# Cross-attention and expert FFN on one core: the first and the last groups of the attention stage reordered, and the gate's softmax split at its half

### Which function is being tuned?

```python
q = einsum('bsd,ed->bse', layernorm(x), Wq) + bq
k = einsum('bsd,ed->bse', ctx, Wk) + bk
v = einsum('bsd,ed->bse', ctx, Wv) + bv
x = x + einsum('bqk,bkd->bqd', softmax(q @ k^T), v)
...
n = layernorm(x)
probs = softmax(einsum('BTC,CE->BTE', n, gate_w), axis=-1)
top_p, top_idx = top_k(transpose(probs, (0, 2, 1)), cap)      # cap = 2 * T / E
h = gelu(einsum('BElC,ECH->BElH', take(n, top_idx), w1))
y = einsum('BElH,EHC->BElC', h, w2) * top_p[..., None]
out = x + scatter_add(y at top_idx)
```

### What does the change do?

`ones_set`: the memset of `onesb` moves to the head of POOL's program, and PE runs 28 fp16 matmuls on it before it waits for the first keys. ACT loads its table with an exponential of a constant ahead of `keys`. The folded keys go to two banks and are copied by halves, and the bias product goes to a fourth bank. The integers that the search needs (`step_bits`) are made by DVE after the statistics of group 2 and not ahead of those of group 0. The tiles of group 6 go to `bank[0..2]` and `wide[0]`, those of group 7 to `wide[1..3]` and `bank[3]`; both groups signal and are added in halves of two tiles (`add_late`). Three warming transposes become one in groups 4 and 5, and group 6 has one as well. The last two tiles no longer get their variance from DVE's statistics (`last_stats`) but from ACT's squares, as all others. The gate's softmax is split 16 and 16; the first part's maximum stands in group 5 of the loop in place of group 6, and its exponential ahead of the last copy of turned weights on ACT. The low bits (`lower`) are taken inside `bisect`.

```diff
         consts = sem("consts")
+        ones_set = sem("ones_set")
         bits_set = sem("bits_set")
...
-        N_CONST = 15
...
-        REST = 2
+        N_CONST = 14
...
+        HALF = NC // 2
...
-            return bank[i] if g == NG - 1 else wide[:, i]
+            if g == NG - 2:
+                return bank[i] if i < 3 else wide[:, 0]
+            if g == NG - 1:
+                return wide[:, i + 1] if i < 3 else bank[3]
+            return wide[:, i]
...
         def _(pool):
+            pool.memset(onesb[:], 1.0).then_inc(ones_set, 1)
             pool.memset(identf[:], 0.0).then_inc(bits_set, 1)
...
                                pattern=[[1, P]], channel_multiplier=-1).then_inc(consts, 1)
-            pool.memset(onesb[:], 1.0).then_inc(consts, 1)
             pool.memset(floor_[:], 0).then_inc(consts, 1)
...
             n = 0
-            for lo, hi in ((0, NC - 3 * GT), (NC - 3 * GT, NC - 2 * GT), (NC - 2 * GT, NC - GT)):
+            for lo, hi in ((0, HALF), (HALF, NC - 2 * GT), (NC - 2 * GT, NC - GT), (NC - GT, NC)):
                 n += 1
...
                 factors(lo, hi, n)
-            pool.wait_ge(squared, NC - REST)
-            pool.tensor_scalar(ve2[:, NC - GT:NC - REST], ss2[:, NC - GT:NC - REST], EPS, None, ALU.add).then_inc(var2, 1)
-            pool.wait_ge(stats1, 2 * NG + 2)
-            pool.tensor_scalar(ve2[:, NC - REST:NC], mv1[:, GT - REST:GT, 1], EPS, None, ALU.add).then_inc(var2, 1)
-            factors(NC - GT, NC, n + 2)
...
+            act.wait_ge(consts, N_CONST)
+            act.activation(warm[:], neghalf[:, 0:1], ACT.Exp)
...
             def keys():
...
             def folded_keys():
-                act.wait_ge(folded, 4)
-                act.activation(qk[:, :, :, 0:S], wide[:, 0].rearrange("p (k b s) -> p k b s", k=KC, b=B),
-                               ACT.Copy).then_inc(qk_ready, 1)
-                act.wait_ge(folded, 5)
-                act.activation(qk_bias[:].rearrange("p b s -> p (b s)"), wide[:, 1, 0:B * S], ACT.Copy).then_inc(qk_bias_ready, 1)
+                for k in range(KC):
+                    act.wait_ge(folded, 4 + k)
+                    act.activation(qk[:, k, :, 0:S], wide[:, k, 0:B * S].rearrange("p (b s) -> p b s", b=B),
+                                   ACT.Copy).then_inc(qk_ready, 1)
+                act.wait_ge(folded, 6)
+                act.activation(qk_bias[:].rearrange("p b s -> p (b s)"), wide[:, 3, 0:B * S], ACT.Copy).then_inc(qk_bias_ready, 1)
             def folded_values():
-                act.wait_ge(folded, 6)
+                act.wait_ge(folded, 7)
                 act.activation(wvT[:, :, C:CX], wide[:, 2, 16:16 + KC * EX].rearrange("p (k s) -> p k s", k=KC),
...
                 src = (wide[:, 0], bank[2])[q]
-                act.wait_ge(folded, 7 + q)
+                act.wait_ge(folded, 8 + q)
                 act.activation(v_sb[:, 2 * q], src[0:S, 0:VX], ACT.Copy).then_inc(v_ready, 1)
...
                 wait_count(act, squared, GT * g)
-                for i in range(GT - (REST if g == NG - 1 else 0)):
+                for i in range(GT):
                     act.wait_ge(x1_ready, GT * g + i + 1)
...
                     values(1)
-            copy_turned(NG - 1)
-            for g in range(NG - 3, NG):
-                squares(g)
...
-            gate_exp(0, NC - 3 * GT, 0)
-            gate_exp(NC - 3 * GT, NC, 1)
+            gate_exp(0, HALF, 0)
+            copy_turned(NG - 1)
+            for g in range(NG - 3, NG):
+                squares(g)
+            gate_exp(HALF, NC, 1)
...
+            pe.wait_ge(ones_set, 1)
+            for _ in range(28):
+                pe.matmul(bank[2][:, 0:P], onesb[:], onesb[:], start=True, stop=True)
             pe.wait_ge(kv_loaded, 32)
...
                     for k in range(KC):
-                        t = pe.matmul(wide[:, 0, m * 256:(m + 1) * 256], wq_sb[:, k, m * P:(m + 1) * P], kT[:, k, :],
+                        t = pe.matmul(wide[:, m, 0:B * S], wq_sb[:, k, m * P:(m + 1) * P], kT[:, k, :],
                                       start=(k == 0), stop=(k == KC - 1))
-                t.then_inc(folded, 1)
+                    t.then_inc(folded, 1)
                 for k in range(KC):
-                    t = pe.matmul(wide[:, 1, 0:B * S], bq_sb[:, k:k + 1].to_broadcast([P, P]), kT[:, k, :],
+                    t = pe.matmul(wide[:, 3, 0:B * S], bq_sb[:, k:k + 1].to_broadcast([P, P]), kT[:, k, :],
                                   start=(k == 0), stop=(k == KC - 1))
...
                 pe.wait_ge(prbT_ready, g + 1)
-                if g == NG - 1:
+                if g == NG - 2:
                     pe.wait_ge(score_ready, NG)
                     pe.wait_ge(extra_ready, NG)
+                elif g == NG - 1:
+                    pe.wait_ge(x1_ready, GT * (NG - 2))
+                    pe.wait_ge(prbT_ready, NG)
                 else:
...
                 for i in range(GT):
+                    if g == NG - 2 and i == 3:
+                        pe.wait_ge(x1_ready, GT * g - GT + 1)
                     t = pe.matmul(attended_bank(g, i)[:, 0:VX], prbT[g % 2][:, i * P:(i + 1) * P], v_sb[:, g // GB, :],
                                   start=True, stop=True)
-                    if g == NG - 1 and i == GT - REST - 1:
+                    if g >= NG - 2 and i == GT // 2 - 1:
                         t.then_inc(attended, 1)
...
             pe.wait_ge(gate_ready, KC)
-            pe.wait_ge(qk_ready, 1)
+            pe.wait_ge(qk_ready, KC)
             scores(0)
...
                     values(1)
-                elif g < NG - 1:
+                elif g < NG - 2:
                     if g == 2:
                         pe.wait_ge(v_ready, 4)
-                    keep_warm(bank[2], 3)
+                    keep_warm(bank[2], 3 if g < 4 else 1)
                 if g == 0:
...
                                   ALU.subtract).then_inc(gate_ready, 1)
-            dve.wait_ge(consts, N_CONST)
-            for r in range(ROUNDS):
-                dve.tensor_scalar(step_wide[:, r], step_wide[:, r], BITS - RB * (r + 1), None,
-                                  ALU.logical_shift_left).then_inc(bits_ready, 1)
-            dve.wait_ge(bits_ready, ROUNDS)
-            dve.tensor_copy(step_bits[:], step_wide[:]).then_inc(bits_ready, 1)
...
             def tile_stats(g):
...
-            def add_last():
-                g, n = NG - 1, GT - REST
-                dve.wait_ge(extra_ready, NG)
+            def add_late(g):
+                n, late = GT // 2, g - (NG - 2)
+                dve.wait_ge(extra_ready, g + 1)
                 dve.wait_ge(x1_ready, GT * g)
                 for h in range(2):
-                    dve.wait_ge(attended, NG + h)
+                    dve.wait_ge(attended, g + late + h + 1)
                     for i in range(h * n, (h + 1) * n):
-                        dve.reciprocal(rinv[:, i:i + 1], bank[i][:, CX:VX]).then_inc(rinv_ready, 1)
+                        dve.reciprocal(rinv[:, i:i + 1], attended_bank(g, i)[:, CX:VX]).then_inc(rinv_ready, 1)
                     for i in range(h * n, (h + 1) * n):
-                        dve.wait_ge(rinv_ready, g + i + 1)
+                        dve.wait_ge(rinv_ready, NG - 2 + GT * late + i + 1)
                         residual(g, i)
...
-            def last_stats():
-                dve.wait_ge(x1_ready, NC)
-                dve.wait_ge(var1, NG)
-                dve.wait_ge(stats1, 2 * NG)
-                keep_wait(dve, dve_passed)
-                for i in range(GT - REST, GT):
-                    t = dve.bn_stats(st1[:, i, :], xcols(NG - 1)[:, i, :])
-                t.then_inc(stats1, 1)
-                dve.wait_ge(stats1, 2 * NG + 1)
-                for i in range(GT - REST, GT):
-                    t = dve.bn_aggr(mv1[:, i, :], st1[:, i, :])
-                t.then_inc(stats1, 1)
...
             variance(2)
+            dve.wait_ge(consts, N_CONST)
+            for r in range(ROUNDS):
+                dve.tensor_scalar(step_wide[:, r], step_wide[:, r], BITS - RB * (r + 1), None,
+                                  ALU.logical_shift_left).then_inc(bits_ready, 1)
+            dve.wait_ge(bits_ready, ROUNDS)
+            dve.tensor_copy(step_bits[:], step_wide[:]).then_inc(bits_ready, 1)
             tile_stats(3)
             variance(3)
-            for g in range(NG - 1):
-                if g + 2 < NG:
-                    scale_scores(g + 2)
-                    row_max(g + 2)
+            for g in range(NG - 2):
+                scale_scores(g + 2)
+                row_max(g + 2)
                 if g + 4 < NG:
                     tile_stats(g + 4)
+                if g == NG - 3:
+                    dve.wait_ge(rstd2, 1)
+                    below_max(0, HALF, 0)
                 invert_sums(g)
...
                     variance(g + 4)
-                if g == NG - 2:
-                    dve.wait_ge(rstd2, 1)
-                    below_max(0, NC - 3 * GT, 0)
```

(21 more changed lines are left out.)

### What does the profiler show before the change?

One profiled execution on the slowest core, in us unless ns is written; L12 is line 12 of the kernel. 1 busy time (PEld: TensorE's weight loads), 2 busy tenths in 40 slices (PEclk: granted clock), 3 DMA queues, 4 the chain that ended last, 5 costly groups with the idle time before them and its releaser, 6 DMA issues.

```text
span 503.6 us, 9489 instructions
## 1 busy us (share of the span) xinstructions
PE 460.6 (91%) x3204; PEld 412.2 (82%) x3204; DVE 309.9 (62%) x825; ACT 211.5 (42%) x517; POOL 189.0 (38%) x175
## 2 busy tenths in 40 slices
PE   6999455568999999999999999999999999999992
PEld 5888344467999899989998999899989989999992
DVE  3787788877457545754665475557555664665450
ACT  1568498002244425524442354245424533452331
POOL 3322400051083518143722554174518252813332
PEclk9999655569999999999999999999999999999998
DMA  8963844023242615171517243433525171503131
GB/s 291 360 217 124 294 172 173 1 53 110 93 76 55 171 48 85 32 208 34 83 16 203 53 75 78 130 66 62 149 59 85 43 208 27 79 22 43 21 43 21
DMA packets 35666, 52.44 MB, mean 104 GB/s; under 512 B 3009, under 2 KB 28994, under 8 KB 35138
## 3 DMA queue, kind: packets, MB, share of 16 engines
q1 hardware_dynamic: 22400, 34.37, 20.5%
q0 software_dynamic: 12288, 17.08, 19.6%
q10 hardware_dynamic: 962, 0.80, 0.5%
HBM read 35.17 MB, written 16.92 MB: 103 GB/s over the span
## 4 chain that ended last, share of the span: by engine, by line
PE 77%; DVE 8%; issue 1%; POOL 1%; ACT 0%; DVEq 0%; POOLq 0%
PE wide L865 36%; PE bank L856 35%; PE bank L698 3%; DVE over L1124 2%; DVE floor L1137 1%; PE bank L831 1%; DVE cand L1119 1%; DVE reached L1131 1%; PE bank L815 1%; PE bank L902 1%; PE wide L698 1%; POOL out_dram L491 1%; PE bank L865 1%; DVE w1lo L1289 1%; DVE x_all L1024 0%
## 5 line engine op out<-in xcount | busy, mean ns | idle before, releaser
L865 PE MATMUL wide<-w2hi,hhi 128*128 128x256 f32 x504 | 145.4, 289 | 0.0
L491 POOL DMA_INDIRECT out_dram<-ysb,sidx x64 | 102.2, 1596 | 111.5 <-ACT ysb L651 95.1
L865 PE MATMUL wide<-w2hi,hlo 128*128 128x256 f32 x504 | 142.5, 283 | 0.0
L865 PE MATMUL wide<-w2lo,hhi 128*128 128x256 f32 x504 | 142.1, 282 | 0.0
L638 ACT ACTIVATE hraw<-bank 128x512 f32<-128x512 f32 (+1 forms) x136 | 77.6, 571 | 127.7 <-PE bank L856 124.6
L483 POOL DMA_INDIRECT xg<-xn_rows,gidx x64 | 65.2, 1018 | 156.8 <-issue 89.4
L1281 DVE CAST hhi<-hraw 128x512 fp32r<-128x512 f32 (+1 forms) x136 | 57.9, 426 | 86.9 <-ACT hraw L638 82.3
L865 PEld LDWEIGHTS wide<-w2hi,hhi 128*128 128x128 f32 x504 | 95.3, 189 | 3.7
L865 PEld LDWEIGHTS wide<-w2lo,hhi 128*128 128x128 f32 x504 | 95.1, 189 | 3.4
L865 PEld LDWEIGHTS wide<-w2hi,hlo 128*128 128x128 f32 x504 | 94.9, 188 | 0.0
L1283 DVE TENSOR_TENSOR hlo<-hraw,hhi 128x512 fp32r<-128x512 f32 (+1 forms) x136 | 90.4, 665 | 4.7
(11 more groups left out here) (175 smaller groups left out, 466.4 us busy)
## 6 DMA issues: line engine op xcount, KB each, us to landing
raw<-in_w_dram SPq DMA_DIRECT2D x16, 1024.0 KB
xn_rows<-x_all SPq DMA_DIRECT2D x4, 1060.0 KB, 4.0
raw<-in_x_turned_dram SPq DMA_DIRECT2D x8, 512.0 KB, 8.7
x_all<-in_x_dram SPq DMA_DIRECT2D x8, 512.0 KB, 9.7
out_dram<-x_all SPq DMA_DIRECT2D x8, 512.0 KB, 3.4
xg<-xn_rows,gidx POOLq DMA_INDIRECT x64
out_dram<-ysb,sidx POOLq DMA_INDIRECT x64
ctxT<-in_ctx_turned_dram ACTq DMA_DIRECT2D x1, 256.0 KB, 3.4
```

The source lines that it names most:

```text
L491: pool.indirect_dma_start(out=out_rows, out_offset=at, in_=ysb[g][:, i, :], in_offset=None, compute_op=ALU.add).then_inc(rows_added, 16)
L865: t = pe.matmul(y_tile(g, i, last), hh[s % 4][:, at:at + P], w[:, j, :], start=(j == 0 and m == 0 and (alone or i % 2 == 0)), stop=(j == H ...
```

### What were the times without the change?

| | before |
|---|---|
| median of 3 runs | 505.44 us (503.3 to 505.83) |
| profiled execution | 505.29 us |
| its span | 503.6 us |
| PE busy | 460.6 us (91%) |
| DVE busy | 309.9 us (62%) |
| ACT busy | 211.5 us (42%) |
| POOL busy | 189.0 us (38%) |
| granted PE clock, 0 to 52 us | 1.00 |
| granted PE clock, 56 to 100 us | 0.50 |

### What was predicted before the run?

The prediction took attention's end to be bound by a chain through PE, DVE and POOL: 3.4 us there, about 0.3 from transposes, 0.1 to 0.2 lost to the softmax, 0.1 returned; 505.4 - 3.5 = 501.9 us, range 499.6 to 504.4.

### Did it help?

The edit saved 0.68% of the run time.

The changed kernel takes 501.84 us (median of 11 runs, 498.61 to 502.23), the kernel before 505.27 us (11 runs beside them, 501.98 to 505.83). The ratio is 0.9932 with a 95% interval of 0.9909 to 0.9955, that is 3.4 us less (2.3 to 4.6). A second round on another occasion gave 500.28 against 505.05 us, ratio 0.9935 (0.9906 to 0.9964), 3.3 us by the ratio. The times of both kernels stand in groups about 1.7 us apart (near 498.5, 500.3 and 502.0 after; near 501.6, 503.4 and 505.3 before), so a median jumps from group to group.

A forecast was written before the change was run, and what follows sets the result against it.

The forecast's parts named there:

- At the start nothing is won: Start, up to the first scores: PE has no idle time, so split key copies, earlier table load and warming matmuls gain nothing.
- The attention's end: Groups 5 to 7 up to the last factors: group 6 attended at once, factors near 58.9 against 62.3, 3.4 us less.
- Four halves of 1.1 us: DVE's residuals of groups 6 and 7: four halves of about 1.1 us each, from near 52.3 to near 56.8.
- ACT's squares would end last: End of attention: ACT's twelve squares, 0.5 us apart, end near 57.6, after DVE's halves near 56.8; POOL's sum and power follow.
- The warming transposes left out: PE in groups 4 and 5: two warming transposes less, 0.16 us each, bring about 0.3 us more.
- The later step bits, absorbed: DVE in group 2: the moved step bits cost about 0.9 us, which a later wait should absorb.
- A second softmax part of 16 tiles for 12: Gate's softmax: the larger second part costs 0.1 to 0.2 us; the low bits taken aside return 0.1.
- All that follows only shifts: Search and experts: they should only shift, as the clock is already 0.50 there.
- The feared way to a slower kernel: Experts' stage: PE, idle from about 55 us, regains full clock later, costing over 3.5 us: 507 us; chance of slower 0.06.

### Why was the prediction right in time, and where a step of it missed?

The main cause of the measured gain is the reordered end of attention. From the start of group 5's attend to the start of the search it took 16.55 us before (48.27 to 64.82) and takes 13.77 after (45.85 to 59.62), 2.78 us less. With everything of the change but the 28 matmuls at the start, this stretch was 13.77 us as well, and the search began 3.50 us earlier than before: 2.78 here, 0.43 from fewer warming transposes in the middle and 0.29 at the start. That kernel's ratio to the kernel before was 0.994 (0.9912 to 0.9969), 3.0 us, where the whole change gained 3.4 and 3.3 us in its two rounds.

Of the 2.78 us, 1.12 belong to the banks. Before, PE could not attend the second last group (group 6) until DVE had emptied the banks it shared, a wait of 1.27 us. With that group put back into the shared banks, and PE kept busy through the wait by ten warming transposes, the stretch was 14.89 us. The other 1.66 us come from the rest of the reordering together: the gate's maximum moved from ahead of group 6's residuals into a stretch in which DVE waited for PE (its idle time there went from 1.38 to 0.32 us), signals for every two tiles of group 6, variances from ACT's squares and the other split of the softmax. Of these only the variances were measured alone, 0.2 us; how the rest divides is not shown.

**The forecast of 501.9 us, 3.5 us less: measured 501.84 us.** The number is in part luck. The two profiled executions differ by 5.0 us, as a gain at the start of nearly 2 us came on top of a gain at the end that was smaller than forecast. The ratios give 3.4 and 3.3 us, and why the average holds less than the traced pair is open: both kernels' times stand in groups 1.7 us apart, and the pair is of unlike groups.

**"At the start nothing is won": this step failed.** The forecast held that matmuls ahead of the first load shorten nothing, as the first scores follow the keys' products on PE without a gap. The row was read rightly, but that PE is busy without a gap says nothing of its pace. The profile's clock column reads 1.00 there, and the forecast put nothing for a faster pace of these products (3.75 us for eight fp32 matmuls of 256 columns, 469 ns each). They ran at about half of full pace: after the change the same eight take 1.97 us, 246 ns each. The Trainium skill, "TensorE: Matmul & The Clock Gate", "What's actually happening", says that the array's clock is cold, at 1.2 GHz, until it has been busy for a while, and then is 2.4 GHz; by that rule the first products run at half pace unless something ran ahead of them, and the durations here agree. The first scores then started 3.75 us sooner (10.41 for 14.16), of which 1.84 us reached DVE's first scaled scores, as DVE still had the statistics of group 1 to make, for which x came late; at the attend of group 0 it was 1.98. Taking out the 28 matmuls alone put the keys' products back to 3.75 us and the search 1.7 us later in the trace, but the time, 501.85 us, can't be told from that of the changed kernel. Adding them alone to the kernel before gained 1.5 us on the average of the nine executions below 510 us (ratio 0.997, 0.9944 to 0.9997); the two others took 531 and 532 us.

**The attention's end, 3.4 us with the variances, up to the last factors: right in mechanism, somewhat less.** The forecast had group 6 attended at once in banks of its own and DVE running through. This brought 2.94 us: 2.72 up to the last residual and 0.22 on the way to the factors. Four halves of 1.1 us were forecast; they take from 50.02 to 54.54, 4.5 us. The forecast that ACT's squares would end last held: the last ended at 55.50, which is 9.65 us behind the start of group 5's attend, where the forecast's 57.6 was 9.3 behind it. POOL then took 1.45 us for 1.34. These two make up most of what is missing. What the forecast had not seen is the second thing that the banks of their own do. When group 6 was put back into the shared banks, the granted clock fell to 0.50 within PE's gap of 1.38 us and both attends took 3.8 us, so the search began 3.9 us later; with the gap filled by warming transposes the clock stayed at 1.00 and it was only 1.3 us later, 1.1 of it from group 5's attend on. Each is one traced execution. The kernel before had a like wait of 1.27 us, and there the clock fell only near 55 us, in the midst of the last attend (3.22 us for eight matmuls). It cost little: DVE had group 6's residuals to make until 57.50 and took up the first tiles of group 7 at 57.58.

**The warming transposes left out, 0.3 us: 0.44 from the attend of group 0 to that of group 5.** Right, but the sum counted two transposes of 0.16 us where two are gone in each of two groups. Three took 0.49 us and one takes 0.27, which is 0.22 us less in each group, and the steps from attend to attend are shorter by just that in groups 4 and 5 and by nothing in groups 1 to 3.

**The later step bits, absorbed: right.** DVE makes them at 18.91 us, and the attend of group 1 comes 1.98 us earlier, as that of group 0 does.

**A second softmax part of 16 tiles for 12, 0.1 to 0.2 us, with 0.1 back for the low bits: 0.16 lost on balance.** Nearly right.

**All that follows only shifts: right.** From the cast of the keys to the end it is 438.8 us before and 439.0 after. The feared way to a slower kernel was a later return of the full clock in the experts' stage. The return did come later behind the cast, 47.6 us (at 107.2) for 41.3 before (at 106.1), but before the clock fell once more, from 109.5 to 113 us, and on balance nothing was lost.

Open: what sets the groups of 1.7 us. How soon PE runs at full pace at the start is hardly it: in the two traces in which the 28 matmuls brought it only past 8 us, the attend of group 0 starts at 21.66 and 21.77 us, in the two of the changed kernel at 21.64 and 21.50. The return of the clock after the search may be a part. From cast to end it took 437.0 and 438.1 us in the two traces in which the clock came back 42.0 and 43.5 us behind the cast and stayed, and 438.7 to 439.0 in the six in which it came back after more than 47 us or fell once more. No execution of the lowest group of either kernel was traced.

### What carries over to other kernels?

An engine that is busy without a gap may still be at half pace: compare the duration of one matmul at the start with that of the same form later, and not with the clock column alone. Where two groups share banks near the end of a loop, ask not only what the wait costs but whether the matmuls behind it run at the lower clock: in the one execution traced with such a gap that second price was 2.7 us, where the wait was 1.1. Work of DVE that stands between PE's last results and their use is better put where DVE waits anyway. Running PE ahead moves its idle time elsewhere, here to the gap before the first exponentials; in two traced executions the clock fell in or just behind that gap, and they took 15 and 28 us longer than the others of their kernels.

### What was not expected of the hardware?

**The clock column reads 1.00 from the start, but the first matmuls run at half pace.** Without matmuls ahead, the fp32 products of 256 columns take 469 to 520 ns each until near 13 us, at a granted clock of 1.00 in every window; afterwards 246 to 283 ns. The Trainium skill, "TensorE: Matmul & The Clock Gate", "Seeing it yourself", warns that the trace's clock events have been seen to be unreliable on trn2 and should not be fully trusted; the durations here agree.

**Matmuls ahead don't bring full pace at one fixed time.** In six traces with the same 28 matmuls of 3.0 to 3.2 us from 1.06 us on, the first products behind them ran at full pace from their start at 4.7 to 5.0 us in three traces (1.13 us for four), changed pace within the first four in another (1.61 us), and were still at half pace until past 8 us in two:

```profile
5.00 2.08 PE L707 MATMUL bank<-ctxT,wkT 128*128 128x256 f32 x4 [0.77 <-DMA wkT<-in_Wk_turned_dram]
6.87 1.91 PE L707 MATMUL wide<-ctxT,wkT 128*128 128x256 f32 x4
...
9.49 1.97 PE L722 MATMUL wide<-kT,wq_sb 128*128 128x256 f32 x8 [0.28 <-issue]
```

That is the kernel with group 6 in the shared banks and the gap filled. As DVE's statistics stand in the way anyway, its first scores, at 12.15 us, still came nearly in time: its attend of group 0 starts 0.13 us later than in the changed kernel.

**The length of the gap doesn't decide whether the clock falls.** PE's idle time before the first exponentials was 1.60 and 1.51 us in the two traces of the changed kernel, and the clock stayed at 1.00. It was 1.50 us with the 28 matmuls alone and 1.47 us with the variances by DVE, and there the clock fell to 0.50, in the first at 15.9 us, 0.1 us after PE had stopped, in the second at 17.4 us, 0.4 us after PE had taken up work again, to stay so until near 55 us; these executions took 531 and 516 us. What decides it is open. None of the 21 timed executions of the changed kernel took longer than 502.34 us.
